# Two banks for consecutive products, evictions first on VectorE, and weight quarters moved to other slots

### What does this kernel compute?

```python
x = x + jnp.tanh(g_xattn[0]) * _L0_xattn_ref(_layernorm(x, axis=-1), ctx_2048, Wq, bq, Wk, bk, Wv, bv, Wo, bo)
x = x + jnp.tanh(g_ffn[0]) * _L0_ffn_ref(_layernorm(x, axis=-1), gate_w, w1, w2, w3)
# attention: 16 heads of 16 rows; the softmax runs over ctx's 512 columns
q = einsum('oc,bct->bot', Wq, x) + bq; k, v = the same of ctx
out = einsum('bhts,bhks->bhkt', softmax(q k * SCALE), v); return einsum('oc,bct->bot', Wo, out) + bo
# experts: the weights of the two best, normalized
out = out + (silu(x @ w1[e].T) * (x @ w3[e].T)) @ w2[e].T * cw[:, e:e + 1]
```

### What does the change do?

Consecutive products go to MA and MC by turns, over projections and outputs alike, and wait for the eviction of the product before the last. v3 moves to step 7, t0 and t1 to 12 and 13. On VectorE the eviction of a projection comes ahead of `on`. In slot 0 ScalarE evicts k and q, and no weight quarters are split; slots 8 and 9 take two more each. SyncE issues the broadcast ahead of the k writes, and both q parts and one quarter ahead of the read of K.

```diff
-        EXTRA = {0: "k0", 1: "k1", 2: "q0", 3: "q1", 4: "v0", 5: "v1", 6: "v2", 8: "o0", 9: "o1",
-                 10: "v3", 13: "t0", 14: "t1", 15: "lg"}
-        ON_AT, LN_AT, XN_AT, XN2_AT, CS_AT, SPLIT_AT = 5, 7, 8, 11, 12, 3
+        ORDER = ("k0", "k1", "q0", "q1", "v0", "v1", "v2", "v3", "o0", "o1", "t0", "t1", "lg")
+        EXTRA = {0: "k0", 1: "k1", 2: "q0", 3: "q1", 4: "v0", 5: "v1", 6: "v2", 7: "v3", 8: "o0", 9: "o1",
+                 12: "t0", 13: "t1", 15: "lg"}
+        ON_AT, LN_AT, XN_AT, CS_AT, XN2_AT, SPLIT_AT = 5, 6, 8, 10, 11, 3
+
+        def bank(name):
+            return (MA, MC)[ORDER.index(name) % 2]
+
...
-        BUSY = {"k0": 4, "k1": 10, "q0": 4, "q1": 8, "v0": 3, "v1": 3, "v2": 3, "v3": 8}
+        BUSY = {"k1": 14, "q1": 6, "v0": 2, "v1": 2, "v2": 2, "v3": 6}
...
             if t.i is None and t.add == 0:
-                steps, first = (15, 15, 15, 15), At(None, 0, 0)
-            elif t.i is None and t.add == 1:
-                steps, first = (1, 3, 5, 7, 9, 11, 13, 14), At(None, 0, 4)
+                return []
+            first = At(t.i, 4 * t.mul, 4 * t.add)
+            if t.i is None and t.add == 1:
+                steps, first = (1, 3, 5, 7, 9, 11, 13, 14), At(None, 0, 0)
             elif t.i is None and t.add == B:
-                steps, first = (0, 2, 4, 6, 8, 10, 12, 13), At(None, 0, QUARTERS - 12)
+                steps = (0, 2, 4, 6, 7, 9, 10, 11, 12, 13)
             elif t.i is None and t.add == B + 1:
-                steps, first = (7, 7), At(None, 0, QUARTERS - 4)
+                steps, first = (2, 2, 10, 10), At(None, 0, QUARTERS - 6)
             else:
-                steps, first = (2, 6, 9, 12), At(t.i, 4 * t.mul, 4 * t.add + 4)
+                steps = (2, 7, 12, 14)
...
+                    def load_next():
+                        nxt = t.before(-1)
+                        wait(sp, g.cc, nxt, 16, 0, s_bog)
+                        wait(sp, g.xc, nxt, 16, 0, s_bog)
+                        wait(sp, g.cl, nxt, 1)
+                        load_ctx(nxt)
+                        load_x(nxt)
+
+                    if p and not b_:
+                        load_next()
                     if c:
...
-                    if a:
-
-                        wait(sp, g.qk, t, KQ_READS, 0, s_bog)
-                        wait(sp, g.kh, t, 1, 1)
-                        write(k_dram, ks, 0, (0, 1), g.kst)
...
                     if a:
-                        wait(sp, g.kl, t, 1, 1)
+
+                        wait(sp, g.qk, t, KQ_READS, 0, s_bog)
+                        wait(sp, g.kh, t, 1, 1)
+                        write(k_dram, ks, 0, (0, 1), g.kst)
+                        wait(sp, g.kl, t, 1, 1, s_bog)
                         write(k_dram, ks, 1, (2,), g.kst)
-                    if p:
-
-                        nxt = t.before(-1)
-                        wait(sp, g.cc, nxt, 16, 0, s_bog)
-                        wait(sp, g.xc, nxt, 16, 0, s_bog)
-                        wait(sp, g.cl, nxt, 1)
-                        load_ctx(nxt)
-                        load_x(nxt)
+                    if p and b_:
+                        load_next()
                     if a:
                         weights(0, 3)
                         wait(sp, g.qh, t, 1, 1, s_bog)
                         write(q_dram, qs, 0, (0, 2), g.qst)
+                        wait(sp, g.ql, t, 1, 1, s_bog)
+                        write(q_dram, qs, 1, (1,), g.qst)
+                        weights(3, 5)
 
                         wait(sp, g.kst, t, KQ_WRITES, KQ_WRITES, s_bog)
                         wait(sp, g.full, t, 2 * VS, -2 * VS)
                         if t.i is None and t.add == 0:
                             sp.wait_ge(s_pads, 16 * 2)
                         read(K, k_dram)
-                        wait(sp, g.ql, t, 1, 1, s_bog)
-                        write(q_dram, qs, 1, (1,), g.qst)
                         wait(sp, g.qst, t, KQ_WRITES, KQ_WRITES, s_bog)
                         read(Q, q_dram)
-                        weights(3, 10)
+                        weights(5, 10)
                     else:
...
-                        if a and not guard:
-                            for n in range(WFS):
-                                load_quarter(At(None, 0, n))
+                        if a:
+                            if not guard:
+                                for n in range(2):
+                                    load_quarter(At(None, 0, n))
+                                act.wait_ge(s_wq, 16 * 3)
+                            for name in ("k0", "k1", "q0", "q1"):
+                                m = int(name[1])
+                                f, bias = (qf, bq_c) if name[0] == "q" else (kf, bk_c)
+                                act.wait_ge(g.a_full, A_USES[name] + 1)
+                                act.activation(f[:, m, :], bank(name)[:, :], ACT.Identity, scale=1.0 / WS,
+                                               bias=bias[:, m:m + 1]).then_inc(g.a_free, 1)
...
+                    if not guard and t.i is None and t.add == 1:
+                        for n in range(2, WFS):
+                            load_quarter(At(None, 0, n))
...
-                        if c and v == ON_AT:
...
-                                dve.tensor_scalar(f[:, m, :], MA[:, :], 1.0 / WS, bias[:, m:m + 1], ALU.mult, ALU.add)\
-                                    .then_inc(g.a_free, 1)
+                                if b_:
+                                    dve.tensor_scalar(f[:, m, :], bank(name)[:, :], 1.0 / WS, bias[:, m:m + 1],
...
-                                    in0=MA[:, (m % 2) * C:(m % 2 + 1) * C].rearrange("p (h c) -> p h c", h=H),
+                                    in0=bank(name)[:, 0:C].rearrange("p (h c) -> p h c", h=H),
...
+                        if c and v == ON_AT:
+
+                            wait(dve, g.oz, bc, OZ, OZ + 16)
+
+                            wait(dve, g.ol, bc, 1, 1)
+                            if a:
+
+                                wait(dve, g.kl, t, 1, 1)
+                            dve.tensor_tensor(on[:, :, :], osum[par][:, 0:CT, :], zc[:, :, :], ALU.mult)\
+                                .then_inc(g.on, 1)
+                            wait(dve, g.on, bc, 1, 2)
+                            dve.tensor_copy(os_[:, 0], on[:, :, :]).then_inc(g.oh, 1)
+                            low(bc, os_, on, g.oh, g.ol)
                         if t.i is None and t.add == 0 and not guard and v == SPLIT_AT:
...
-                                dve.scalar_tensor_tensor(out=rest(bc, m), in0=MC[:, :], scalar=tgs_c,
+                                dve.scalar_tensor_tensor(out=rest(bc, m), in0=bank(name)[:, :], scalar=tgs_c,
...
-                    wait(pe, g.a_free, t, NA, A_USES[what])
+                    n = A_USES[what]
+                    if n == 0:
+                        wait(pe, g.a_free, t, NA)
+                        wait(pe, g.c_free, t, NCU, 1 - 2 * NCU)
+                    elif n >= 2:
+                        wait(pe, g.a_free, t, NA, n - 1)
+                    into = bank(what)
                     if what[0] == "v":
-                        i = m % 2
...
+                def output(b, name, a):
+                    into, n = bank(name), C_USES[name]
+                    if a and n < 2:
+
+                        wait(pe, g.a_free, b, NA, 3 * NA + n - 1)
+                    wait(pe, g.c_free, b, NCU, 1 + {"o0": 0, "o1": 0, "t0": 1, "t1": 2, "lg": 4}[name])
```

More of the change, by code:

```diff
@@ L617, in slot @@
                         if not guard:
+                            pool.wait_ge(g.xl, 1)
                             constants()
@@ L925, in slot @@
                                 inverse_sums(bc, a or b_)
-                        what = EXTRA.get(v, "")
-                        name = what[0:2]
+                        name = EXTRA.get(v, "")
                         if c and a and v == 1:
                             inverse_sums(bc, a or b_)
-                        if c and v == ON_AT:
[L932 to L942, removed]
                         if a and name in A_USES:
@@ L952, in slot @@
                                     wait(dve, g.ol, t, 1, -1)
-                                dve.tensor_scalar(f[:, m, :], MA[:, :], 1.0 / WS, bias[:, m:m + 1], ALU.mult, ALU.add)\
-                                    .then_inc(g.a_free, 1)
+                                if b_:
+                                    dve.tensor_scalar(f[:, m, :], bank(name)[:, :], 1.0 / WS, bias[:, m:m + 1],
+                                                      ALU.mult, ALU.add).then_inc(g.a_free, 1)
                                 if m == CT - 1:
@@ L978, in slot @@
                             dve.wait_ge(s_bog, 2)
-                        if c and name in C_USES and what[2:] != "a":
+                        if c and name in C_USES:
                             wait(dve, g.c_full, bc, NCU, C_USES[name] + 1)
@@ L983, in slot @@
```

(37 more changed lines are left out.)

### What did one profiled run look like?

How to read it: one execution, slowest core, us unless ns; L and a number is a source line. 1 busy time by engine, 2 the same in 40 slices (tenths; PEclk the granted TensorE clock), 3 DMA queues, 4 the chain that set the end, 5 groups by cost and what they waited for, 6 DMA issues and landing times.

```text
span 842.9 us, 14098 instructions
## 1 busy us (share of the span) xinstructions
PE 657.0 (78%) x4335; PEld 305.1 (36%) x4336; DVE 429.9 (51%) x769; ACT 317.6 (38%) x391; POOL 229.0 (27%) x176
## 2 busy tenths in 40 slices
PE   5728477987797787988898732328999999999993
PEld 4602112232321222323222120225666666666661
DVE  5656455846747567465563845394333333333330
ACT  0014455735565556555577600001222222222221
POOL 4012012411422224122220100143334544354422
PEclk8859869978889988796999865558999999999997
DMA  7576676737738577375576754754776787855433
GB/s 225 178 235 192 205 239 188 258 88 252 245 98 267 157 243 229 87 263 198 164 254 172 213 161 124 246 192 109 194 193 175 198 220 231 217 105 87 87 51 38
DMA packets 64435, 153.43 MB, mean 182 GB/s; under 512 B 8261, under 2 KB 13894, under 8 KB 62854
## 3 DMA queue, kind: packets, MB, share of 16 engines
q1 hardware_dynamic: 44848, 98.58, 35.6%
q0 software_dynamic: 9632, 22.55, 14.0%
q10 hardware_dynamic: 9910, 31.75, 13.0%
HBM read 92.04 MB, written 58.46 MB: 179 GB/s over the span
## 4 chain that ended last, share of the span: by engine, by line
PE 46%; DMA 20%; DVE 16%; issue 9%; POOL 3%; SPq 2%; PEldq 1%; ACT 1%; POOLq 0%; DVEq 0%; ACTq 0%
PE S L1434 15%; PE O L1455 8%; DMA weight_parts<-wp 6%; DMA ocz<-inverse_sums 6%; PE O L1296 6%; PE MA L1331 4%; DMA out<-yo,slot_out 3%; PE MC L1351 3%; PE S L1257 3%; DMA q_parts<-qs 3%; DVE wp L857 2%; PE MC L1331 2%; PE S L1421 2%; DVE wp L855 2%; POOL rstd L612 1%
## 5 line engine op out<-in xcount | busy, mean ns | idle before, releaser
L747 ACT ACTIVATE prob<-S 128x1024 f32<-128x1024 f32 x256 | 245.7, 1023 | 229.3 <-PE S L1257 158.4
L1296 PE MATMUL O<-prob,V 128*32 128x512 f32 x1024 | 155.0, 681 | 0.0
L1434 PE MATMUL S<-W,xT 128*128 x1032 | 149.0, 301 | 1.2 <-DVE xT L1197 1.2
L1257 PE MATMUL S<-Q,K 48*128 48x512 f16 x512 | 92.9, 422 | 51.6 <-ACT prob L747 43.7
L1434 PEld LDWEIGHTS S<-W,xT 128*128 128x128 f16 x1032 | 99.9, 98 | 38.5 <-issue 1.4
L676 POOL DMA_INDIRECT out<-yo,slot_out x43 | 68.9, 1603 | 121.6 <-ACT yo L797 71.4
L1455 PE MATMUL O<-W,hT 128*128 (+1 forms) x344 | 90.3, 381 | 1.0 <-DVE hT L1217 1.0
L1257 PEld LDWEIGHTS S<-Q,K 48*128 48x128 f16 x512 | 19.8, 95 | 180.4 <-ACT prob L747 150.8
L1205 DVE SCALAR_TENSOR_TENSOR hh<-S,act 128x320 f32<-128x320 f32 x43 | 21.1, 492 | 122.1 <-PE S L1434 122.1
L857 DVE SCALAR_TENSOR_TENSOR wp<-wf,wp 128x1024 f16<-128x1024 f32 x48 | 73.2, 1526 | 1.7
L610 POOL TENSOR_SCALAR veps<-mv 128x2 f32<-128x2 f32 x16 | 6.2, 385 | 197.7 <-DVE mv L997 101.6
(11 more groups left out here) (152 smaller groups left out, 706.2 us busy)
## 6 DMA issues: line engine op xcount, KB each, us to landing
wf<-wall ACTq DMA_DIRECT2D x48, 512.0 KB, 5.7
weight_parts<-wp SPq DMA_DIRECT2D x46, 512.0 KB, 6.9
W<-weight_parts SPq DMA_DIRECT2D x10, 2048.0 KB, 10.3
K<-k_parts SPq DMA_DIRECT2D x8, 1024.0 KB, 9.7
Q<-q_parts SPq DMA_DIRECT2D x8, 1024.0 KB, 7.4
k_parts<-ks SPq DMA_DIRECT2D x24, 256.0 KB
q_parts<-qs SPq DMA_DIRECT2D x24, 256.0 KB
ctx<-ctx_in SPq DMA_DIRECT2D x8, 512.0 KB, 10.4
```

The costliest lines, as they stand in the source:

```text
L747: act.activation(prob[:, u % RING, :], S[u % 2][:, :], ACT.Exp, scale=SCALE).then_inc(g.exp, 1)
L1257: last = pe.matmul(S[u % 2][:, s * T:(s + 1) * T], K[par][r0:r0 + rows_, 2 * g4 + n, st * P:(st + 1) * P], Q[par][r0:r0 + rows_, 2 * g4 + ...
L1296: last = pe.matmul(O[g4 % 2][2 * DK * j:2 * DK * (j + 1), :], V[par][:, st, head(g4, j), :], prob[:, u % RING, (j % 2) * T:(j % 2 + 1) * T ...
L1434: last = pe.matmul(ps, xT[par][:, xp * TT + k, :], W[:, bass.ds(off + (w * WCOL + (2 * k + n) * F), F)], start=(k == 0 and (xp, w) == (0, 0)),
```

### How fast was the old version?

| | us |
|---|---|
| median of 3 runs | 844.95 (843.52 to 846.76) |
| profiled execution, its own time | 844.76 |
| its span | 842.9 |

### Faster or slower?

New time over old: 0.9215, so faster.

The changed kernel took 778.46 us (median of 4 runs, 776.78 to 781.21) against 845.07 us (843.52 to 846.76): a ratio of 0.9215, 95% interval 0.918 to 0.9249. That is 66.6 us less. The profiled spans are 842.9 and 775.0 us, 67.9 us apart, and can be laid side by side by slots. In the table slot 0 ends with the first exponential, and slots 2 to 9 begin where SyncE issues the copy of the sums (`zl`), which waits for the last eviction of the slot before. Each number is the difference of two such starts in one profile.

A forecast was written before the change was run, and what follows sets the result against it. The prediction took TensorE to set the pace in the middle slots, with two stalls and slow matmuls behind them. Its terms, 35 + 7 + 4 - 4 = 42 us saved, gave 803 us, range 782 to 828.

The forecast's parts named there:

- the start: Slot 0: without weight quarters there, the first exponentials start when Q has landed, an estimated 7 us earlier.
- the slots from 2 on: The five full slots: both stalls go, 7 us gained in each, 35 us in all.
- the end: Slots 8 and 9: four quarters move there, two ahead of `on`, two ahead of the second normalization; 4 us lost.
- slot 7: Not in the sum, which counted a gain in five full slots only.
- Each stall: Waits of 4.13 and 3.72 us in a full slot, each with some 2 us more for slow matmuls.
- held back: Full slots: 7 us counted of 12, for the load of x, the second normalization and busy DMA engines.
- the second stall: Full slots: t1 waits 3.72 us for t0's eviction from bank MC, behind a weight quarter; the other bank removes it.
- the first stall: Full slots: 4.13 us until v1's eviction, behind `on` and the broadcast; v2 and v3 would no longer wait.
- The quarters: Weight quarters leave slot 0 for slots 8 and 9: first exponentials 7 us earlier, 4 us lost later.
- Slot 1: It stores one quarter ahead of the reads: 4 us gained.
- The reservations: Full slots: VectorE may wait for x, the second normalization has a step less, DMA engines already 0.66 busy.
- The rival, slots held by the DMA queue: Stalls return as waits for x and Q, late quarters lengthen the tail: 852 us; no own chance, slower 0.07.

### Why was the prediction right in direction and too small?

It said 803 us with a range of 782 to 828; measured were 778.46 us, 3.5 us below the range. Two terms of its sum were too small, the start (7 us, measured 21.2) and the slots from 2 on (35, measured 51.3), and one loss was too small, the end (4, measured 9.3).

**The main cause** was seen: TensorE sat behind evictions that VectorE did late. (A slot is one pass of the attention loop; slots 2 to 7 are the ones that do all three stages.) The eviction of the product v1 stood behind `on`, the division by the sums, which waits for a DMA, 24.0 us in six slots. The eviction of the transpose t0 stood behind the cast of ctx and a quarter of the expert weights, which waited for no DMA in the kernel before; they were long, 2.25 and 3.03 us against 0.78 and 1.22 elsewhere, while GpSimd ran subtractions beside them. The prediction named the quarter, but not why it was late. With only the order changed in the kernel before (evictions ahead of `on`, t0 and t1 one step earlier so that t0's eviction comes ahead of the quarter, the cast and the quarters at other steps) it took 806.43 us against 843.71, and slots 2 to 7 took 286.9 us instead of 326.8. That is 39.9 of the 51.3 us by which the whole change shortened them. In the changed kernel that quarter is still long beside GpSimd (1.65 and 3.04 us, against 0.68 and 1.22), but t0's eviction now stands ahead of it; how much the cast adds, which is shorter at its new step, was not separated.

**The first step that failed: the start.** The prediction let the first exponentials start 7 us earlier; they start 21.2 us earlier (37.33 against 58.57). The 7 was an estimate of when Q had landed, where a row of the profile before has it: the first scores were done at 46.97, so the wait for the fourth weight quarter alone was 11.6 us. With the quarters put back into the changed kernel the first exponential came at 48.39, 11.1 us later. The other 10 us weren't in the sum at all: the second product of k no longer waits for the eviction of the first behind VectorE's other work (it starts at 10.06 and not at 18.21), and the read of Q is issued 9.3 us earlier. With one bank for each group put back the first exponential came at 41.59, so the second bank gave 4.3 of them; the rest was not separated.

**The second: slot 7 was put at nothing, and too much was held back in the others.** Seven us in each of slots 2 to 6, 35 in all, was the estimate; they gave 43.3 us (278.6 to 235.3). Slot 7 has the same two stalls, as the list of waits shows six of each, and gave 8.0 us more (48.2 to 40.2). Each stall with the slow matmuls behind it was put at some 6 us. Measured over the twelve of slots 2 to 7, the two waits were 44.8 us and the same matmuls took 20.3 us less after the change, 5.4 us each. New waits of 14.2 us came against that, some 2.4 a slot, where the prediction had held back 5.

**The reason given for the second stall was wrong.** The prediction took t1's wait away by sending t1 to the other bank. With one bank for each group put back, the changed kernel took 784.62 us, 6.2 more; slots 2 to 7 were only 1.1 us longer and no stall of the old kind returned, only a wait of the second output product for the eviction of the first (12.3 us in five slots). With the two banks kept, but t0 and t1 a step later again and the quarter ahead of t0's eviction, it took 794.92 us: t1 was free, but the wait for the same evictions came back at the logits behind it, 16.9 us in six slots. What took the stall away is that t0 is evicted ahead of the quarter. For v1 the bank does a part: with `on` first and the broadcast late again the two banks left 12.7 us of a wait of 25.4 (788.99 us). The Trainium skill, Perfetto Trace Analysis, section Optimizing Tensor Performance, advises rotating independent matmul groups through PSUM banks so that an eviction overlaps the next group. The trace agrees at the start: with one bank the second product of k waited 3.18 us for the eviction of the first and started at 13.72 us, with two at 10.06. In slots 2 to 7 the order of the evictions was worth far more.

**Removing the first stall by itself gave no gain that could be told.** With only `on` moved behind the eviction the kernel before took 843.79 us (829.46 to 846.79) against 843.67 (841.79 to 846.61), runs too far apart to settle a few us: the wait for v1's eviction vanished, and the wait of t1 grew from 19.4 to 35.0 us over six slots, as the quarter ahead of t0's eviction now waited for a store that stands behind the read of Q (25.9 us in six slots). The prediction added the two stalls as if each could be had alone; that the change took both at once is why that part of the sum came near.

**The quarters** were booked as a gain at the start and a loss of 4 us at the end. Against the kernel before, the end is 9.3 us longer (4.5 in slot 8, 4.8 behind it), and that is net of what the rest of the change gave there: with the quarters put back into the changed kernel the end was 15.1 us shorter. That kernel took 775.09 us, with runs that overlap those of the change: the move as a whole brings no gain that could be told. **Slot 1** gave 4.6 us, 4 were forecast. The reservations came true in small: VectorE waits 10.4 us for the load of x over slots 2 to 7, TensorE 4.8 us for the second normalization and 9.4 us for t1's eviction at the logits. The rival, slots held by the DMA queue, did not come, but it is nearer now: the chain of work that ended last runs in these slots through the q writes (13.0%), the weight stores (10.1%) and the load of x (6.8%), where before the broadcast led with 14.5% and none of these had 3%.

Together: 43.3 + 8.0 + 21.2 + 4.6 - 9.3 = 67.8 us of span (67.9 unrounded), where 42 were forecast; the start is 14 of the missing 26, the slots 16, and the end takes back 5. What of the last 11.4 us in slots 2 to 7 (286.9 to 275.5) belongs to SyncE's order and what to v3's earlier step was not separated; putting `on` first and the broadcast late together cost 11.8 us there.

### What carries over to other kernels?

On an engine that works in a fixed order, put what another engine waits for ahead of whatever waits for a DMA or runs long; here a second buffer behind the same late eviction left half of the wait. Two stalls in one loop aren't a sum: take one away, see in the list of waits whether the other grew, and look which store or read gates it. And when work is moved out of the start, read from the trace when the next input had landed, and count what the same work will wait for where it goes.

### What did the hardware show beside this?

The two halves of the first normalization on VectorE (fp32, SBUF to SBUF) took 2.74 us beside two memsets of V on GpSimd in the kernel before:

```profile
12.62 2.74 DVE L897 TENSOR_SCALAR xn<-residual,mv,rstd 128x512 f32<-128x512 f32 x2 [0.62 <-POOL rstd L612]
12.80 1.83 POOL L592 MEMSET V<- 128x1024 f32 x2
```

and 1.00 us in the changed kernel, which makes GpSimd's constants wait for the first part of x:

```profile
12.64 1.00 DVE L919 TENSOR_SCALAR xn<-residual,mv,rstd 128x512 f32<-128x512 f32 x2 [0.62 <-POOL rstd L622]
...
16.33 1.83 POOL L602 MEMSET V<- 128x1024 f32 x2
```

The 1.74 us more are about the 1.83 us of the memsets. In the kernel before, the first product of k is evicted behind these two instructions (at 17.32), and its second product waits for that. The long instructions of the full slots look alike: in slot 4 of the kernel before the cast ended 0.55 us after the subtraction on GpSimd beside it, and the quarter's second instruction 1.09 us after the next one, some 0.1 to 0.2 us less than each takes elsewhere. The Trainium skill, SBUF — State Buffer, section "SBUF: two separate sides", says that VectorE in a two-port mode and GpSimd share a pair of ports under an exclusive lock, so that the one that comes second waits for the whole instruction; the rows of the normalization agree with that, though none shows in which mode it ran, and no run here took the memsets away alone.
